# Rescheduling the stages ahead of the experts: fillers, q's and v's taps, the norms, the ranks and a table fetch

## The diff under test

Fillers (matmuls on zeros) are put into TensorE's list in four places, and the turns, the token scores and the projections stand in another order. ScalarE does q's first tap; VectorE does q's other eight taps on the whole grid instead of on halves. The first half of v moves from VectorE to ScalarE (nine products) and GpSimd (eight adds). k's norm is taken alone; q's norm no longer enters the scores that are ranked, but the scale and bias of the exponential, and its steps stand between those of the ranks. The cut weights `aw` are summed on GpSimd. The rsqrt takes its immediate numbers from a table of constants. A gelu of one column stands behind the exponential in ScalarE's list. Two constant rows move from GpSimd to ScalarE, one bank of scores takes 8 tiles early instead of 10, and in the second layer norm the work on the second chunk stands behind the first chunk's normalisation.

```diff
-QKV_ORDER = (..., (Q, 3), (K, 2), (Q, 4), (K, 3), (K, 4), ...
+QKV_ORDER = (..., (Q, 3), (Q, 4), (K, 2), (K, 3), (K, 4), ...
-XG_FIRST = 10
+XG_FIRST = 8
...
 # GpSimd
-            pool.memset(xn_hi[C:C1, :].bitcast(F32), 1.0).then_inc(hl_rows, 1)
-            pool.memset(xn_lo[C:C1, :].bitcast(F32), 0.0).then_inc(hl_rows, 1)
...
+            pool.tensor_copy(aw[:, :], pars[0:C, P_A:P_A + NK]).then_inc(aw_copied, 1)
...
+            w1_low(0)
+            w1_low(1)
+            for t in range(1, 9):
+                pool.wait_ge(v_prod, t + 1)
+                if t == 1:
+                    pool.tensor_tensor(half(vc, 0), v_product(0), v_product(1), ALU.add).then_inc(v_add, 1)
+                else:
+                    pool.wait_ge(v_add, t - 1)
+                    pool.tensor_tensor(half(vc, 0), half(vc, 0), v_product(t), ALU.add).then_inc(v_add, 1)
+            w1_low(2)
+            w1_low(3)
...
 # ScalarE
+            act.activation(grid(qkc[:, 0:PIX]), tap_all(Q, 0), ACT.Identity, scale=tap_weight(Q, 0),
+                           bias=conv_bias(Q)).then_inc(q_first, 1)
...
             k_evict(0)
             k_square(0)
+            for t in range(5):
+                v_tap(t)
+            k_evict(1)
...
+            k_square(1)
             turn_copy(K, 0, 1)
...
             turn_copy(K, 1, 4)
+            act.wait_ge(q_tap, 8)
...
+            act.activation(sqj[:, :], qkc[:, 0:PIX], ACT.Square, accum_out=ssq[:, 0:1]).then_inc(q_squared, 1)
+            for t in range(5, 9):
+                v_tap(t)
             act.wait_ge(nmax_done, 1)
-            act.activation(ex[:, :], sc[:, :], ACT.Exp, bias=nmax[:, 0:1]).then_inc(exp_done, 1)
+            act.activation(ex[:, :], sc[:, :], ACT.Exp, scale=rn["r"][:, 0:1], bias=nbias[:, 0:1]).then_inc(exp_done, 1)
+            act.wait_ge(q_squared, 1)
+            act.activation(warm[:, :], ssq[:, 0:1], ACT.Gelu)
...
 # VectorE
-                n = mark(dve.tensor_scalar(at["v"], v, guard, None, op))
+                n = mark(dve.tensor_tensor(at["v"], v, const(guard), op))
...
-            need(mark(dve.tensor_copy(aw[:, :], pars[0:C, P_A:P_A + NK])))
...
-            for t in range(9):
-                taps(Q, qkc, t, q_tap)
...
+            for t in range(1, 9):
...
+                o = grid(qkc[:, 0:PIX])
+                dve.scalar_tensor_tensor(o, tap_all(Q, t), w, o, ALU.mult, ALU.add).then_inc(q_tap, 1)
+                if t <= 4:
+                    pool_block(8 + t)
...
-            v_conv = v_taps()
-            for _ in range(3):
-                next(v_conv)
-            dve.wait_ge(ssq_done, 3)
+            dve.wait_ge(k_squared, 2)
             need(mark(dve.tensor_tensor(ssq[:, 1:2], ssq[:, 1:2], ssq[:, 2:3], ALU.add)))
-            for _ in rsqrt(rn, slice(0, 2), ssq[:, 0:2], 1e-24, ALU.max):
-                next(v_conv, None)
+            for _ in rsqrt(rn, slice(1, 2), C, ssq[:, 1:2], K_GUARD, ALU.max):
...
+            dve.wait_ge(q_squared, 1)
+            q_norm = rsqrt(rn, slice(0, 1), C, ssq[:, 0:1], K_GUARD, ALU.max)
+            next(q_norm)
...
 # TensorE
+            idle(3, 3)
+            turn(0)
+            idle(3, 0)
...
+            for n in range(3):
+                project_qkv(n)
+            idle(2, 6)
+            turn(1)
+            turn(2)
+            pe.wait_ge(x_in, 16)
+            x_scores(0, XG_FIRST)
+            for n in range(3, projected(V, 2)):
...
+            k_convolve(0)
+            k_convolve(1)
...
-            for t in range(4):
-                v_convolve(t)
-            pe.wait_ge(rnorm_done, 1)
+            v_convolve(0)
+            pe.wait_ge(rk_done, 1)
...
-            for t in range(4, 9):
+            for t in range(1, 7):
                 v_convolve(t)
...
+            v_convolve(7)
+            v_convolve(8)
             pe.wait_ge(v_half, 1)
...
             turn2(0)
+            idle(2, 2)
```

More of the change, by code:

```diff
@@ L64 @@
 K_BG = K_GTHR + E * E
-K_END = K_BG + E
+K_RSQ = K_BG + E
+K_NEG = K_RSQ + NT
+K_EPS1 = K_NEG + NT
+K_EPS2 = K_EPS1 + NT
+K_GUARD = K_EPS2 + NT
+K_END = K_GUARD + 1
 LN1_FIRST = PH
@@ L95, in owner, with owner2 @@
 def owner(k):
+    return 2 if k in (15, 19) else (0, 1, 2, 0)[k % PH]
+def owner2(k):
     return (0, 1, 2, 0)[k % PH]
-def owner2(k):
-    return (0, 1, 0, 0)[k] if k < PH else (0, 1, 2, 0)[k % PH]
 def owned(k, who, of):
@@ L157, in build @@
         vc = sb("vc", [C, PIX])
+        nbias = sb("nbias", [C, 1])
+        warm = sb("warm", [C, 1])
         sqj = sb("sqj", [C, PIX])
@@ L195, in build, with v_product @@
         y0 = pooled
+        def v_product(t):
+            return hf[0:C, t * HP:(t + 1) * HP]
         xt_in = [sem(f"xt_in{i}") for i in range(len(XT_PIECES) - 1)]
@@ L209, in build @@
         vconv_done, v_half = sem("vconv_done"), sem("v_half")
-        kconv_done, k_ready, q_tap, q_ready, v_tap, v_ready = (
-            sem(n) for n in ("kconv_done", "k_ready", "q_tap", "q_ready", "v_tap", "v_ready"))
-        ssq_done, rnorm_done, spread_done = sem("ssq_done"), sem("rnorm_done"), sem("spread_done")
+        kconv_done, k_ready, q_first, q_tap, v_prod, v_add = (
+            sem(n) for n in ("kconv_done", "k_ready", "q_first", "q_tap", "v_prod", "v_add"))
+        aw_copied, aw_set = sem("aw_copied"), sem("aw_set")
+        q_squared, k_squared, rk_done, spread_done = (
+            sem(n) for n in ("q_squared", "k_squared", "rk_done", "spread_done"))
         qkt_done, qkt_copied, score_done = sem("qkt_done"), sem("qkt_copied"), sem("score_done")
@@ L240, in tap, with tap_all @@
             return padded(g)[:, r:r + POOL // 2, dx:dx + POOL]
+        def tap_all(g, t):
+            dy, dx = divmod(t, 3)
+            return padded(g)[:, dy:dy + POOL, dx:dx + POOL]
         def grid(ap):
@@ L339, in _, with w1_low @@
                     normalise(k, xte, normed)
-            pool.wait_ge(w_hi, 1)
-            for i in range(E):
+            for t in range(6, 9):
+                diagonal(t, K, t)
+            pool.tensor_copy(aw[:, :], pars[0:C, P_A:P_A + NK]).then_inc(aw_copied, 1)
+            for i, kk in enumerate(KEEP[NK:]):
+                j = CUTS.index(kk)
+                pool.wait_ge(aw_copied, i + 1)
+                pool.tensor_tensor(aw[:, j:j + 1], aw[:, j:j + 1], pars[0:C, P_A + NK + i:P_A + NK + i + 1],
+                                   ALU.add).then_inc(aw_set, 1)
+            for t in range(9):
+                diagonal(9 + t, V, t)
+            def w1_low(i):
                 s = slice(i * HID, (i + 1) * HID)
                 pool.tensor_tensor(w1_lo[:, s], w1s[:, s], w1_hi[:, s].bitcast(F32), ALU.subtract).then_inc(w_lo, 1)
+            pool.wait_ge(w_hi, 1)
+            w1_low(0)
[9 more added lines that the diff above has]
+            w1_low(3)
             pool.wait_ge(w_hi, 2)
@@ L347, in _ @@
                 pool.tensor_tensor(w2_lo[:, s], w2s[:, s], w2_hi[:, s].bitcast(F32), ALU.subtract).then_inc(w_lo, 1)
-            for t in range(6, 9):
-                diagonal(t, K, t)
-            for t in range(9):
-                diagonal(9 + t, V, t)
+            pool.wait_ge(ln2_rstd, 1)
+            normalise(2, x2t, normed2)
             pool.wait_ge(ln2_rstd, 2)
@@ L385, in _ @@
             take(3)
+            take(4)
             act.wait_ge(w1_in, 32)
             act.activation(w1_hi[:, :], w1s[:, :], ACT.Copy).then_inc(w_hi, 1)
-            take(4)
             act.wait_ge(w2_in, 16)
@@ L393, in conv_bias, with tap_weight, v_tap @@
                 return pars[0:C, P_BDW + g:P_BDW + g + 1]
+            def tap_weight(g, t):
+                return pars[0:C, P_DW + 9 * g + t:P_DW + 9 * g + t + 1]
+            def v_tap(t):
+                if t == 0:
+                    act.wait_ge(pool_done, projected(V, 2))
+                    act.activation(grid(v_product(0)), tap(V, 0, 0), ACT.Identity, scale=tap_weight(V, 0),
+                                   bias=conv_bias(V)).then_inc(v_prod, 1)
+                else:
+                    act.activation(grid(v_product(t)), tap(V, t, 0), ACT.Copy,
+                                   scale=tap_weight(V, t)).then_inc(v_prod, 1)
             def k_evict(b):
@@ L406, in k_square @@
                 act.activation(half(sqj, b), half(qkc, b, PIX), ACT.Square, accum_out=ssq[:, 1 + b:2 + b]).then_inc(
[L407 removed]
+                    k_squared, 1)
+            act.wait_ge(pool_done, projected(Q, NB - 1))
+            act.activation(grid(qkc[:, 0:PIX]), tap_all(Q, 0), ACT.Identity, scale=tap_weight(Q, 0),
+                           bias=conv_bias(Q)).then_inc(q_first, 1)
+            act.wait_ge(xn_one, 1)
+            act.activation(xn_hi[C:C1, :], xn[C:C1, :], ACT.Copy).then_inc(hl_rows, 1)
+            act.activation(xn_lo[C:C1, :], xn[C:C1, :], ACT.Copy, scale=0.0).then_inc(hl_rows, 1)
             k_evict(0)
             k_square(0)
[L411 to L417 removed]
+            for t in range(5):
+                v_tap(t)
+            k_evict(1)
+            act.wait_ge(k_squared, 1)
```

(141 more changed lines are left out.)

45 lines of the change are left out of this document (16 added, 29 removed).

## What the kernel has to compute

```python
def conv(x):                                    # x: layer norm over the channels
    qkv = einsum('bchw,oc->bohw', x, w_qkv) + b_qkv
    qkv = qkv.reshape(b, 3*c, 24, 2, 24, 2).max(axis=(3, 5))
    qkv = conv_general_dilated(qkv, w_dw, 'SAME', feature_group_count=3*c) + b_dw   # 3x3, depthwise
    q, k, v = split(qkv, 3)                     # 8 heads of 12 channels, 576 pixels
    q = q / clip(norm(q), 1e-12)
    k = k / clip(norm(k), 1e-12)
    attn = einsum('bhcn,bhdn->bhcd', q, k) * temperature
    out = sum(topk_softmax(attn, kk) @ v * a for kk, a in ((6, a1), (8, a2), (9, a3), (9, a4)))
    out = gelu(out)
    out = repeat(repeat(out, 2, axis=2), 2, axis=3)
    return einsum('bchw,oc->bohw', out, w_proj) + b_proj

x = x + conv(ln_c(x))
t = to_tokens(x)
t = t + ffn(ln_t(t))    # softmax gate, top 2 of 4, 96 -> 384 -> gelu -> 96
```

## Where the time went without the edit

| | us |
|---|---|
| time, median of 3 runs (lowest, highest) | 149.65 (148.18, 151.35) |
| the profiled execution's span | 152.7 |
| PE busy | 138.1 (90%) |
| PEld busy | 99.0 (65%) |
| DVE busy | 118.8 (78%) |
| ACT busy | 72.8 (48%) |
| POOL busy | 27.9 (18%) |
| chain that ended last | PE 71%, DVE 21%, DMA 2%, ACT 2% |

### Its profile

One profiled execution on the slowest core, in us unless ns is written; L12 is line 12 of the kernel. 1 busy time (PEld: TensorE's weight loads), 2 busy tenths in 40 slices (PEclk: granted clock), 3 DMA queues, 4 the chain that ended last, 5 costly groups with the idle time before them and its releaser, 6 DMA issues.

```text
span 152.7 us, 1813 instructions
## 1 busy us (share of the span) xinstructions
PE 138.1 (90%) x586; PEld 99.0 (65%) x586; DVE 118.8 (78%) x322; ACT 72.8 (48%) x107; POOL 27.9 (18%) x43
## 2 busy tenths in 40 slices
PE   6939999989977749989999999999999999999980
PEld 2413875444645417968666687878778787889960
DVE  6899604899999725869997776699999696979693
ACT  3022045302160241133768797757576776766730
POOL 8856201999400000000500000000000000000000
PEclk9995557999999975555999999999999999999997
DMA  4999200000000000000000399940120001000101
GB/s 145 265 230 229 46 0 0 4 0 0 0 0 0 0 0 0 6 0 0 0 0 2 103 251 252 260 115 0 28 68 2 0 4 48 0 0 9 39 0 48
DMA packets 4088, 8.23 MB, mean 54 GB/s; under 512 B 1934, under 2 KB 3166, under 8 KB 3984
## 3 DMA queue, kind: packets, MB, share of 16 engines
q1 hardware_dynamic: 3822, 7.68, 20.4%
q10 hardware_dynamic: 258, 0.45, 1.1%
HBM read 7.17 MB, written 0.96 MB: 53 GB/s over the span
## 4 chain that ended last, share of the span: by engine, by line
PE 71%; DVE 21%; DMA 2%; ACT 2%; issue 1%; ACTq 0%; DVEq 0%
PE psum L852 16%; PE psum L853 15%; PE psum L856 15%; PE psum L922 7%; PE psum L872 5%; DVE qkc L606 5%; PE psum L1043 4%; DVE pooled L576 3%; DVE vc L629 2%; PE psum L865 2%; DMA xte<-xt 2%; PE psum L986 2%; DVE aw L592 2%; PE psum L970 2%; PE psum L995 1%; DVE stats L537 1%
## 5 line engine op out<-in xcount | busy, mean ns | idle before, releaser
L791 DVE TENSOR_TENSOR h_lo<-hf,h_hi 128x960 fp32r<-128x960 f32 (+1 forms) x26 | 28.8, 1109 | 11.6 <-ACT hf L445 10.7
L444 ACT ACTIVATE h_hi<-psum 128x960 fp32r<-128x960 f32 (+1 forms) x26 | 24.3, 935 | 18.0 <-PE psum L856 18.0
L445 ACT ACTIVATE hf<-psum 128x960 f32<-128x960 f32 (+1 forms) x30 | 28.0, 932 | 3.8 <-PE psum L856 3.8
L852 PE MATMUL psum<-xn_hi,w_hi 97*128 97x480 f32 (+1 forms) x60 | 25.1, 418 | 0.7 <-ACT xn_hi L436 0.7
L853 PE MATMUL psum<-xn_hi,w_lo 97*128 97x480 f32 (+1 forms) x60 | 23.3, 389 | 0.0
L856 PE MATMUL psum<-xn_lo,w_hi 97*128 97x480 f32 (+1 forms) x60 | 23.1, 386 | 0.0
L852 PE MATMUL psum<-h_hi,w_hi 128*96 128x480 f32 (+1 forms) x52 | 19.5, 375 | 0.5 <-DVE h_lo L791 0.5
L853 PE MATMUL psum<-h_hi,w_lo 128*96 128x480 f32 (+1 forms) x52 | 19.2, 370 | 0.0
L856 PE MATMUL psum<-h_lo,w_hi 128*96 128x480 f32 (+1 forms) x52 | 19.2, 369 | 0.0
L922 PE MATMUL psum<-xn,pars 97*96 97x480 f32 (+1 forms) x30 | 16.2, 686 | 0.7 <-ACT xn L369 0.7
L576 DVE TENSOR_REDUCE pooled<-psum 96x120 f32<-96x480 f32 (+1 forms) x15 | 9.2, 629 | 7.8 <-PE psum L922 7.7
(11 more groups left out here) (147 smaller groups left out, 194.9 us busy)
## 6 DMA issues: line engine op xcount, KB each, us to landing
gb<-gates SPq DMA_DIRECT2D x4, 720.0 KB, 8.7
xs<-x SPq DMA_DIRECT2D x1, 900.0 KB, 9.8
out<-xs SPq DMA_DIRECT2D x5, 180.0 KB, 2.0
xn<-gates SPq DMA_DIRECT2D x1, 720.0 KB, 15.5
w1s<-w SPq DMA_DIRECT2D x1, 576.0 KB
w2s<-w SPq DMA_DIRECT2D x1, 576.0 KB, 13.4
xte<-xt SPq DMA_DIRECT2D x2, 270.0 KB, 6.3
xte<-xt SPq DMA_DIRECT2D x2, 180.0 KB, 3.9
```

What stands on the lines that cost most here:

```text
L444: act.activation(pair_of(h_hi, n), src, ACT.Gelu)
L445: act.activation(pair_of(hf, n), src, ACT.Gelu).then_inc(gelu_done, 1)
L791: dve.tensor_tensor(pair_of(h_lo, n), pair_of(hf, n), pair_of(h_hi, n).bitcast(F32), ALU.subtract).then_inc(h_split, 1)
L852: pe.matmul(o, w_h, m_h, start=start, stop=False)
```

## On the chip

The kernel now needs 2.6% more time.

The changed kernel takes 153.55 us (median; 152.98 to 156.18) against 150.5 us of the kernel before (148.18 to 152.07) in the same session: a ratio of 1.0261, with a 95% interval of 1.0162 to 1.036. The profiled execution after has a span of 151.2 us and a mean granted clock of 0.921. The ratio rests on four runs of the kernel before. Against 19 runs of it, a variant of the changed kernel that took 153.06 us had a ratio of 1.0146 [1.0056, 1.0235]; so the change makes the kernel slower, but whether by over 2% is not settled.

The account below looks back on a forecast made before the run. The prediction took TensorE at half clock and VectorE's serial chain to bound the stages ahead of the experts. Its terms made 12.7 us, plus 1 us for the second low stretch: 136 us, range 130 to 142.5.

Parts of the forecast that it names:

- v's nine taps: VectorE's chain ahead of the experts: nine taps of 0.51 us leave it, little given back, 4.4 us gained.
- copy of the cut weights: VectorE's chain: this 2.39 us copy leaves for GpSimd, its whole time booked as gain.
- first rsqrt operation: VectorE: 1.80 us against a normal 0.17 should shrink, but now waits for the constants; 1 us gained.
- The fillers: TensorE, 14 to 23 us: if the clock holds, 9.0 busy us become 4.5; 3 us net after fillers and loads.
- Eight whole taps of q: VectorE: eighteen half taps costing 8.3 us become eight whole ones of about 6.5 (an estimate); 1.8 us gained.
- The table load of 1.28 us: ScalarE: this load goes behind the ranks' work, its 1.28 us counted as gain.
- q's norm between the rank steps: VectorE, norms and ranks: nine small operations added between the rank steps, a cost of 1.2 us.
- The second low stretch: TensorE at half clock around 55 to 72.5 us: only 1 us counted; some 5 us more if its clock held.
- The forecast's own strongest objection: Clock falls despite fillers; ScalarE's v products and GpSimd's adds delay scores and first attention product: no gain, 150 us.

Follow-up runs that it names:

- a variant of the changed kernel that took 153.06 us: The changed kernel with GpSimd's six late subtractions moved ahead of its adds of v's products: 153.06 us, ratio 1.0146 to the kernel before.
- a run in which GpSimd had no work in that stretch: The changed kernel with GpSimd's late subtractions ahead of v's adds and the last four v products' adds left out: 149.85 us, ratio 0.9886 to the kernel before.

## Afterwards

### Why the prediction was wrong

The forecast was 136 us (130 to 142.5), and the change made the kernel slower, 153.55 against 150.5 us (a ratio of 1.0261 [1.0162, 1.036]). The change does shorten VectorE's own work; the gain was lost in two places, and part of it was never there.

**Main cause: VectorE waits for GpSimd in the norms and ranks.** The forecast took v's nine taps off VectorE for 4.4 us, "of which little is given back". This step failed. Half of v became adds on GpSimd, and six subtractions for the experts' weights were pushed behind them, so that GpSimd works from 38.01 to 46.6 us, just where VectorE does its chain of small dependent operations. In the changed kernel a two-operand operation on one column took 3.46 us there, against 0.15 in a run in which GpSimd had no work in that stretch; seven such waits sum to 6.6 us. The sign of this stood in the trace of the kernel before, in a row that the forecast used. VectorE's copy of the cut weights, 2.39 us from 29.32 to 31.71, is a copy of 96x3 that takes 0.18 us on GpSimd after the change. It lies within GpSimd's subtractions, one of which ends at 31.69; in the second trace of that kernel the copy ends at 26.91 and a subtraction at 26.89. No run tests this, but the rows fit a wait:

```profile
26.33 3.86 POOL L343 TENSOR_TENSOR w_lo<-w1s,w_hi 97x384 fp32r<-97x384 f32 x4 [10.23 <-ACT w_hi L387]
30.15 3.04 POOL L347 TENSOR_TENSOR w_lo<-w2s,w_hi 128x288 fp32r<-128x288 f32 x4
```

The first rsqrt operation of 1.80 us ended likewise at 7.28, a fill by GpSimd at 7.25. The forecast booked both as gains. It did not ask what they waited for, nor where the work put on GpSimd would collide next.

Against an execution of the kernel before with a span of 148.1 us, VectorE reached the norms 4.4 us earlier and left the ranks 0.3 us later. With only the subtractions held until the attention was turned, the kernel took 148.73 us, 4.5 less than the changed kernel, and the 3.46 us became 0.77.

The operations that waited read two operands in SBUF while GpSimd read SBUF too; those with an operand in PSUM, and reductions of one operand, did not wait. The Trainium skill says in SBUF — State Buffer, sections Who interferes with whom and Summary: rules for kernel authors, that a VectorE instruction with two SBUF inputs contends with a GpSimd instruction that reads SBUF, and that the second to issue blocks until the first finishes. The trace agrees in the main: each of the seven operations that waited has two such inputs and started second, and 0.24 to 0.31 us were measured with one input in PSUM. The traces show more than one instruction's wait: the 3.46 us go from within one GpSimd add through two subtractions of 0.99 us and one of 0.79, and in a run with all eight subtractions ahead of the adds (and four of the adds left out) one tap of q took 6.50 us, to the end of a chain of eight. They also show less: in the kernel before, q's half taps, which read two operands in SBUF, took 0.59 us beside GpSimd's scalings of the diagonal weights (one tensor operand, 0.53 us each) and 0.51 after them. The measurement decides: a chain of GpSimd additions or subtractions can cost one VectorE operation the whole chain.

**Second cause: two v taps between the two attention products.** The forecast did not price them. TensorE waited 7.00 us for VectorE, its granted clock fell to 0.50 (46 to 69.5 us), and then it ran these taps in 2.13 us, with an eviction and a wait behind them, on the way to the first projection. With them put back ahead of the attention the kernel took 150.41 us, 3.1 less than the changed kernel. With the subtractions held and the taps put back it took 147.11, a ratio of 0.9734 [0.9645, 0.9823] to the kernel before.

**The fillers: right in direction, wrong in price.** The forecast had them turn 9 us of TensorE at half clock, from 14 to 23 us, into 4.5, for a net 3 us. That stretch did go to full clock, 1.00. But the 3 us were read from an execution at a granted 0.50 there, whose span of 152.7 us was the longest of its kernel. A second trace of the same kernel has 0.81 in this stretch, and a span of 148.1. Against the first trace VectorE reached the norms 9.2 us earlier (45.90 to 36.67), close to the forecast's terms up to there (3 + 2.39 + 1.8 + 1, and 1.5 for the three v taps that stood ahead of the norms, 9.7); 4.8 of these 9.2 separate the two traces of the kernel before. The fillers also do not hold the clock always: in two of six traces of the changed kernel and its variants the clock was 0.87 from 11 to 24 us, in the others 1.00. No run has the change without its fillers, so what they do apart from the new order of the matmuls is not shown.

**The other terms.** The copy of the cut weights did leave VectorE (2.39 us there, 0.18 on GpSimd). Eight whole taps of q took 7.8 us (1.59 + 3 x 0.80 + 3.77) against 6.5 forecast and 8.3 for the halves: the first ran beside a GpSimd subtraction (to 24.68 us) and the last, 1.24 us, beside an add; the other six took 0.80 to 0.81 each. The first rsqrt operation shrank by 1.64 us, against 1 in the forecast; GpSimd's fill beside it is gone and its form has changed, and which of the two did it was not separated. The table load of 1.28 us moved behind the exponential, off the way, but with the two taps put back the stretch from the first attention product to the first projection still took 2.00 us against 2.39 before, as the two products ran at half clock, in 1.25 and 1.17 us instead of 0.70 and 0.65. q's norm between the rank steps was priced at 1.2 us and came to about 1.7: with GpSimd idle the stretch from the norms to the attention block took 6.5 us, against 7.9 before less six v taps of 0.51. The second low stretch, counted at 1 us, brought nothing: from 55 to 61.5 us the clock stayed at 0.50, as was mostly assumed, and four more token scores cost 0.8 us at that clock.

**The forecast's own strongest objection** named ScalarE's products and GpSimd's adds as holding back the scores and the first product, ending at 150 us. It named the right engine and the wrong way: the adds were done at 41.6 us and the first product started at 50.41, so nothing waited for their result; VectorE's own operations waited while they ran. That its 150 us lies nearer to the measured time than 136 is luck.

Even with both costs undone the kernel stands 11 us above the forecast. Its trace (span 144.7 us) gains 3.4 us on the one of the kernel before with a span of 148.1, where the forecast had 13.7; the 10.3 that are missing can be placed:

- Up to the norms 5.3 us (4.4 gained, 9.7 forecast). VectorE waits 2.2 us for TensorE's last projections (1.67 and 0.49) where v's first three taps used to stand, so those taps gave nothing, and q's taps gave 1.3 us less than forecast. The share of the clock was not separated; from 11 to 24 us that execution had 0.87, and the one that was priced 0.51.
- In the norms and ranks 2.8 us (1.1 lost, 1.7 forecast as gain). GpSimd's four adds still stretch four operations to 0.63 to 0.77 us each, about 2.3 us in all.
- From the attention block to the first projection 0.9 us, and from there to the experts 2.0, of which 0.8 are the token scores.
- The experts themselves took 0.7 us less.

### What to carry to other kernels

Before work is moved to GpSimd, look at what VectorE does at that time: if it runs small operations with two SBUF operands in a dependent chain, each can wait for the addition or subtraction that GpSimd is in, and a chain of these without waits between them was the worst neighbour here. Before an operation's time is booked as a gain, ask why it is long: a copy of 96x3 in 2.39 us is more than its own work. Put GpSimd's work where VectorE waits for another engine, and spare TensorE work into a wait ahead of the chain, not between two of its links. Take a second trace of the kernel before, when its profiled span lies outside its timed runs, before a stretch at low clock is priced from it.

### What the runs showed of the hardware that was not expected

A VectorE operation that normally takes 0.15 us took 3.46 us, and one of 0.80 us took 6.50, through several GpSimd instructions each; in another run the same tap took 3.40 us and ended while GpSimd's chain still ran. GpSimd's adds, each of which waits for a semaphore first, let VectorE in after every one (0.63 to 0.77 us), unless a subtraction followed at once. Why a chain lets VectorE in at one time and not at another was not tried.

The same kernel on one core had mean granted clocks from 0.893 to 0.942 and spans from 152.7 to 146.3 us, with nothing changed. In its two traces the difference lies between 11 and 24 us, where the granted clock was 0.51 in one and 0.87 in the other.
